# Batch 0's row maxima two pairs ahead of q, and up(2) ahead of batch 0's projections

## The chip, the cores and the metric

The kernel runs on one core of one Trainium2 chip. The metric is device time in microseconds of one execution; the kernel before took 337.28 us (median of 3 runs, 336.31 to 337.57). The profiled execution took 335.83 us.

## What is computed

Eight batches (B = 8) of 256 positions (P) with 256 features (D), float32. Two conditioned layers, one after the other.

Layer 0 is an adapter whose weights depend on the batch. `cond` is the (8, 64) condition:

```python
dWd = ((cond @ Wdd.T + bdd) * 0.1).reshape(B, 128, 256)
dWu = ((cond @ Wdu.T + bdu) * 0.1).reshape(B, 256, 128)
down = relu(x @ (Wd + dWd).T + bd)        # per batch
x = x + down @ (Wu + dWu).T + bu
```

Layer 1 is a transformer block with modulation, 16 heads of 16 features:

```python
t = silu(cond @ W_t1.T + b_t1) @ W_t2.T + b_t2
g1, b1, g2, b2, a1, a2 = split(silu(t + c_embd) @ W_c.T + b_c, 6)
h = layernorm(x) * g1 + b1                # per batch
q, k, v = split(h @ W_qkv.T + b_qkv, 3)
attn = softmax(q @ k.T / 4)               # per head, 256 x 256
x = x + ((attn @ v) @ W_o.T + b_o) * a1
h = layernorm(x) * g2 + b2
x = x + (gelu_tanh(h @ W_f1.T + b_f1) @ W_f2.T + b_f2) * a2
```

## The kernel before

The order of the work is written out by hand, as one instruction list per engine (PE, ACT, DVE, POOL) and one list of DMAs on SP's queue; semaphores tie the lists together. An engine executes its list strictly in order, so an instruction that waits holds back all behind it. Large products are split in three matmuls (high x high, high x low, low x high; `three`, L953); each operand therefore exists as a high part, written by ACT, and a low part, written by DVE or POOL.

**Stage 1, the adapter's weights** (to about 48 us). Sixteen 1 MB chunks stream in. PE multiplies each by the conditions, ACT copies (L590), PE transposes back, DVE adds the result to the base weights and writes `w_ad` for all 8 batches (`add_delta_cols`, L823). The last 64 columns come in two halves (`add_delta_half`, L833). `delta_ready` counts these additions; up(0) waits for all nine of them (L1320).

**Stage 2, the fronts** (48 to about 109 us). Each batch b goes through: `down(b)` (PE, L967), relu (ACT), `up(b)` (PE, L977, into bank 7), `x1_sum(b)` (DVE, L734; POOL's `biased(b)` must have added the bias to X before), `stats1(b)` (DVE, L739: bn_stats, bn_aggr, and the small `ve`, L719), `rstd_front(b)` (POOL, a power, L371), `norm1(b)` (DVE, L742), `h1_transpose(b)` (PE, L1005), h1T's high part and its whole on ACT (`h1T_high`, L507), its low part on POOL (`h1T_low`, L385), then `project_q`, `project_k`, `project_v` (PE, banks 0, 1, 2), whose results ACT and DVE split (`q_high`, `q_low` L747, `k_high`, `k_low` L760) or copy (`copy_v`, L528). q and k parts go out to memory (`save`, L259) and come back as stacked tiles (`stack`, L266), which is the layout that scores need.

Batch 0 is special. Its projections (`project_q_first`, `project_k_first`, `project_v_first`, L1034 to L1078) run as the weights' high and low parts become ready. The modulation's columns and rows (`conditions_columns`, `conditions_rows`, L1288, L1294) are computed between: they use banks 3 and 4, and DVE reads them after norm1(2) (L894 to L897).

PE's list from L1327: down(2), h1_transpose(0), down(3), q, k, v of batch 0, conditions_columns, h1_transpose(1), up(2), conditions_rows. Then the loop for b = 1 to 5 (L1337): h1_transpose(b+1), up(b+2), q(b), k(b), v(b), down(b+3). DVE's loop (L879) does x1_sum(b+2), stats1(b+2), q_low(b), norm1(b+2), k_low(b).

**Row maxima of batch 0.** Softmax needs each row's maximum before the scores proper. `max_pair(0, n)` (PE, L1097) computes the scores of heads n and n+1 into two banks, `row_max` (DVE, L781) reduces each bank to one column of negmax. For the later batches these pairs lie within stage 3; for batch 0 there is no earlier stage, so its eight pairs are strewn into the fronts by the table `EARLY_MAX` (L37): `{batch: {place: first head}}`. Place 0 is ahead of q, place 1 between k and v, place 2 behind down. All use banks 3 and 4, so a pair waits (`sm_read`, L1103) until both maxima of the pair before are taken. After the last pair, `negmax_transpose(0)` (L1121) runs behind q of batch 5, then ACT copies and SP writes the row into q_stack.

**Stage 3** (from about 109 us): a loop over the batches with scores, exponentials, values, output projection and MLP, then a tail.

Of the kernel before, what the change touches and what calls it, by code (L numbers as in the profile page):

```python
# [10 lines left out]
B = 8  # L11
# [23 lines left out]
FRONTS = 6  # L35

EARLY_MAX = {2: {2: 0}, 3: {0: 2, 1: 4, 2: 6}, 4: {0: 8, 1: 10, 2: 12}, 5: {0: 14}}  # L37
# [29 lines left out]
def build(nc, x_tok, x_feat, cols_in, hbd_in, ident_in, base_in, small_w, wc_in, wqkv_in, wf1_in, wdelta_in,  # L67
          wf2_in, wo_in, rows_in, bcrow_in, out):
    ctx = ExitStack()
    with ctx:  # L70
# [297 lines left out]
        def _(pool):  # L368
# [66 lines left out]
            def wqkv_low(c):  # L435
                c_ = slice(c * D, (c + 1) * D)
                low(wqkv[1][:, :, c_], wqkv_f[:, :, c_], wqkv[0][:, :, c_]).then_inc(wqkv_lo, 1)
# [9 lines left out]
            pool.wait_ge(w_hi, 3)  # L447
            wqkv_low(2)
            rstd_front(1)
            pool.wait_ge(h1_ready, 2)  # L450
            biased(2)
            pool.wait_ge(ld_rows, 16)
# [252 lines left out]
        def _(dve):  # L705
# [3 lines left out]
            def stats(b, x, ready, bn, bn_ready, mv, st_ready, ve, ve_ready):  # L709
                dve.wait_ge(ready, b + 1)  # L710
                for t in range(TT):
                    last = dve.bn_stats(bn[:, t, :], x[:, t, :])
                last.then_inc(bn_ready, 1)
                dve.wait_ge(bn_ready, b + 1)
                for t in range(TT):
                    last = dve.bn_aggr(mv[:, t, :], bn[:, t, :])
                last.then_inc(st_ready, 1)
                dve.wait_ge(st_ready, b + 1)
                dve.tensor_scalar(ve[:, :], mv[:, :, 1], EPS, None, ALU.add).then_inc(ve_ready, 1)  # L719

# [102 lines left out]
            def add_delta_cols(c0, nc_, at_):  # L823
                dve.scalar_tensor_tensor(w_ad[:, :, c0:c0 + nc_].rearrange("p b c -> p c b"),  # L824
                                         at_.rearrange("p (c b) -> p c b", b=B), DELTA_SCALE,
                                         base[:, c0:c0 + nc_].unsqueeze(2).to_broadcast([128, nc_, B]),
                                         ALU.mult, ALU.add).then_inc(delta_ready, 1)
# [5 lines left out]
            def add_delta_half(half):  # L833

                dve.wait_ge(deltaT_done, NCHUNK // 2 + half)
                add_delta_cols((NCHUNK // 2 - 1) * 64 + 32 * half, 32, PS[:, 3 - half, 0:256])
# [19 lines left out]
            add_delta_half(0)  # L856
            add_delta_half(1)
# [5 lines left out]
            norm1(0)  # L863
            dve.wait_ge(h1tr_done, 1)
# [4 lines left out]
            stats1(1)  # L869
            q_low(0)  # L870
            norm1(1)
            k_low(0)
            def early_max(b, place_):
                if place_ in EARLY_MAX.get(b, ()):
                    n = EARLY_MAX[b][place_]
                    row_max(0, n, M_BANKS[:2])
                    row_max(0, n + 1, M_BANKS[:2])

            for b in range(FRONTS):  # L879
                if b == FRONTS - 1:  # L880
                    early_max(b, 0)
                x1_sum(b + 2)
                stats1(b + 2)
                if b < FRONTS - 1:
                    early_max(b, 0)
                if b >= 1:
                    q_low(b)
                norm1(b + 2)
                early_max(b, 1)
                if b >= 1:  # L890
                    k_low(b)
                early_max(b, 2)
                if b == 0:
                    dve.wait_ge(pe_cond, 5)  # L894
                    modulation(4, M_BANKS[0])
                    dve.wait_ge(ld_wc2, 32)
                    dve.tensor_tensor(a_sb[:, :], PS[0:B, M_BANKS[1], :], a_sb[:, :], ALU.add).then_inc(dve_cond, 1)  # L897
# [54 lines left out]
        def _(pe):  # L952
# [24 lines left out]
            def up(b):  # L977
                pe.wait_ge(relu_ready, b + 1)
                if b >= 1:
                    pe.wait_ge(x1_ready, b)  # L980
                for t in range(TT):
                    m = pe.matmul(PS[:, B_UP, t * D:(t + 1) * D], downT[b % 2][:, t * 128:(t + 1) * 128],  # L982
                                  w_ad[:, b, D:2 * D], start=True, stop=True)
                m.then_inc(up_done, 1)
# [13 lines left out]

            def early_max(b, place_):
                if b == 2 and place_ == 2:  # L1000
                    pe.wait_ge(dve_cond, 4)
                if place_ in EARLY_MAX.get(b, ()):
                    max_pair(0, EARLY_MAX[b][place_], M_BANKS[:2])

# [92 lines left out]
            def max_pair(b, n, banks=M_BANKS):  # L1097
# [4 lines left out]
                if n >= len(banks) - 1:  # L1102
                    pe.wait_ge(sm_read, NH * b + n + RT - len(banks))  # L1103
# [225 lines left out]
            down(3)  # L1329
            project_q_first()  # L1330
            project_k_first()
            project_v_first()
            conditions_columns()
            h1_transpose(1)
            up(2)
            conditions_rows()
            for b in range(1, FRONTS):  # L1337
                h1_transpose(b + 1)
                up(b + 2)
                early_max(b, 0)  # L1340
                project_q(b)
                if b == FRONTS - 1:
                    negmax_transpose(0)
                project_k(b)
                early_max(b, 1)
                project_v(b)
                if b + 3 < B:
                    down(b + 3)
                early_max(b, 2)
# [167 lines left out]
```

## Time and profile before

| what | before |
|---|---|
| time of the profiled execution | 335.83 us |
| its span, first to last instruction | 334.0 us |
| median of the runs | 337.28 us |
| mean granted clock of TensorE | 0.999 |
| chain that ended last | PE 76%, DMA 8%, ACT 6%, DVE 6% |
| instructions on PE / DVE | 2644 / 418 |

The profile is one execution. Times in the trace count from the start of the span, so 1.8 us of the profiled time lie outside it. PE is TensorE's matmuls, DVE VectorE, ACT ScalarE, POOL GpSimd, SPq the DMA queue of SyncE. A row of the timeline begins with the start and the busy time of a run of like instructions; in square brackets at its end stands the engine's idle time before it and which write released it. Matmuls are pipelined, so the duration of one includes a tail beneath the next: the step from start to start is what it costs.

### The profile page before, as it was taken

How to read it: one execution, taken by the hardware profiler on the slowest of the kernel's cores; microseconds unless marked ns; L12 is line 12 of the kernel's file. 1: busy time of each engine (PE TensorE's matmuls, PEld its weight loads, DVE VectorE, ACT ScalarE, POOL GpSimd, SP SyncE). 2: the span in 40 equal slices, each digit the busy share in tenths (PEclk: the TensorE clock that was granted, in tenths of full speed). 3: DMA queues.
4: the chain of work that ended last, by engine and by line, in shares of the span. 5: the costliest groups of instructions: out<-in, count | busy, mean ns of one | idle time of the engine just before them, and what ended most of it. 6: DMA issues, size and time to landing. Idle time of an engine off the chain costs nothing.

```text
span 334.0 us, 6661 instructions
## 1 busy us (share of the span) xinstructions
PE 307.0 (92%) x2644; PEld 237.0 (71%) x2644; DVE 209.1 (63%) x418; ACT 207.5 (62%) x416; POOL 109.6 (33%) x100
## 2 busy tenths in 40 slices
PE   0698889979999899999999999999999999999996
PEld 0232237778879668769769769868977977967995
DVE  0032217676998876777686776787686787721852
ACT  0323024547666874779759759777777886886561
POOL 5000624555352450660440440331233233143220
PEclk9999999999999999999999999999999999999999
DMA  7999999959835325333043034024223201001010
GB/s 286 424 422 422 422 389 407 413 183 330 285 158 190 128 88 197 163 97 96 2 139 116 2 93 146 16 67 126 66 60 102 94 25 41 2 16 52 1 33 31
DMA packets 17743, 52.89 MB, mean 158 GB/s; under 512 B 2080, under 2 KB 4768, under 8 KB 14256
## 3 DMA queue, kind: packets, MB, share of 16 engines
q1 hardware_dynamic: 17712, 52.46, 42.9%
q8 instruction: 21, 0.34, 0.4%
q14 instruction: 10, 0.08, 0.1%
HBM read 41.82 MB, written 10.50 MB: 157 GB/s over the span
## 4 chain that ended last, share of the span: by engine, by line
PE 76%; DMA 8%; ACT 6%; DVE 6%; issue 2%; POOL 1%; SPq 1%; ACTq 0%; DVEq 0%; POOLq 0%
PE PS L958 36%; PE PS L1158 9%; PE PS L1140 7%; DMA ring<-wdelta_in 6%; PE PS L1116 5%; PE PS L1260 4%; PE PS L989 2%; DMA base<-base_in 2%; PE PS L982 2%; ACT h2T_hi L496 2%; PE PS L973 2%; PE PS L1168 2%; PE PS L996 1%; DVE negmax L784 1%; PE PS L1284 1%
## 5 line engine op out<-in xcount | busy, mean ns | idle before, releaser
L784 DVE TENSOR_REDUCE negmax<-PS 128x2 f32<-128x512 f32 x128 | 82.4, 685 | 15.3 <-PE PS L1116 12.5
L653 ACT ACTIVATE probs<-PS 128x512 f32<-128x512 f32 x128 | 69.6, 598 | 29.3 <-PE PS L1140 28.5
L371 POOL TENSOR_TENSOR rs<-ve,neghalf 128x2 f32<-128x2 f32 x16 | 13.8, 864 | 89.8 <-DVE ve L719 89.3
L958 PE MATMUL PS<-wf_hi,g_hi 128*128 128x256 f32 x128 | 38.8, 303 | 0.0
L958 PE MATMUL PS<-h2T_hi,wf_hi 128*128 128x256 f32 x124 | 38.2, 308 | 0.0
L1260 PE MATMUL PS<-ring,hbd 128*32 128x512 f32 x128 | 26.3, 697 | 10.7 <-DMA base<-base_in 10.1
L958 PE MATMUL PS<-wf_lo,g_hi 128*128 128x256 f32 x128 | 36.2, 283 | 0.0
L958 PE MATMUL PS<-wf_hi,g_lo 128*128 128x256 f32 x128 | 36.0, 282 | 0.0
L958 PE MATMUL PS<-h2T_lo,wf_hi 128*128 128x256 f32 x124 | 35.0, 282 | 0.0
L958 PE MATMUL PS<-h2T_hi,wf_lo 128*128 128x256 f32 x124 | 35.0, 282 | 0.0
L1158 PE MATMUL PS<-probs,v_all 128*32 128x256 f32 x512 | 34.3, 385 | 0.2 <-ACT probs L653 0.2
L1140 PE MATMUL PS<-q_stack,k_stack 64*128 64x256 f32 x256 | 32.1, 329 | 1.9 <-ACT probs L653 1.6
L1140 PEld LDWEIGHTS PS<-q_stack,k_stack 64*128 64x128 f32 x256 | 19.1, 184 | 15.3 <-ACT probs L653 10.2
L1116 PE MATMUL PS<-k_stack,q_stack 63*128 63x256 f32 x256 | 28.0, 297 | 1.0 <-DVE negmax L784 0.9
L569 ACT ACTIVATE gelu_f<-PS,cols 128x256 f32<-128x256 f32 x64 | 26.5, 465 | 2.6 <-PE PS L1214 2.4
L707 DVE TENSOR_TENSOR g_lo<-gelu_f,g_hi 128x512 fp32r<-128x512 f32 x32 | 22.0, 688 | 8.8 <-ACT g_hi L578 8.8
L824 DVE SCALAR_TENSOR_TENSOR w_ad<-PS,base 128x512 f32<-128x512 f32 (+1 forms) x9 | 8.4, 954 | 29.2 <-PE PS L1269 24.8
L958 PEld LDWEIGHTS PS<-wf_hi,g_hi 128*128 128x128 f32 x128 | 24.3, 190 | 3.2
L1116 PEld LDWEIGHTS PS<-k_stack,q_stack 63*128 63x128 f32 x256 | 19.5, 186 | 9.8 <-DVE negmax L784 9.3
L958 PEld LDWEIGHTS PS<-h2T_hi,wf_hi 128*128 128x128 f32 x124 | 23.5, 190 | 2.5 <-DVE negmax L784 0.9
L958 PEld LDWEIGHTS PS<-wf_lo,g_hi 128*128 128x128 f32 x128 | 24.5, 191 | 0.0
L958 PEld LDWEIGHTS PS<-wf_hi,g_lo 128*128 128x128 f32 x128 | 24.5, 191 | 0.0
(140 smaller groups left out, 670.3 us busy)
## 6 DMA issues: line engine op xcount, KB each, us to landing
ring<-wdelta_in SPq DMA_DIRECT2D x15, 1024.0 KB, 17.1
qk_scr<-qk_parts SPq DMA_DIRECT2D x7, 1024.0 KB, 4.7
q_stack<-qk_scr SPq DMA_DIRECT2D x24, 256.0 KB, 3.2
k_stack<-qk_scr SPq DMA_DIRECT2D x24, 256.0 KB, 3.4
wf_f<-wf_in SPq DMA_DIRECT2D x2, 1024.0 KB, 13.3
a<-a_scr SPq DMA_DIRECT2D x8, 256.0 KB, 3.3
out<-X SPq DMA_DIRECT2D x7, 256.0 KB, 2.6
ring<-wdelta_in SPq DMA_DIRECT2D x2, 512.0 KB, 19.6
```

The lines of the kernel that those rows point to most:

```text
L371: pool.tensor_tensor(rs[:, :], ve[:, :], neghalf[:, :], ALU.pow).then_inc(rs_ready, 1)
L496: last = act.activation(out_[:, f, :], PS[:, banks[f], 0:P], ACT.Identity, scale=mod[:, g + f, b:b + 1], bias=mod[:, beta + f, b:b + 1])
L569: last = act.activation(gelu_f[:, f, :], PS[:, f1_bank(c, m), f % 2 * P:(f % 2 + 1) * P], ACT.Gelu_apprx_tanh, bias=column(C_BF1 + f))
L653: act.activation(probs[s % 2][:, j].rearrange("p t q -> p (t q)"), bank(S_BANKS[n % 3]), ACT.Exp, scale=DH ** -0.5).then_inc(exp_done, 1)
L707: return dve.tensor_tensor(lo, x, hi.bitcast(FP32), ALU.subtract)
L784: dve.tensor_reduce(negmax[:, :, r * NE * G + e * G + g], bank2(banks[n % len(banks)]), AX.X, ALU.max, negate=True).then_inc(sm_read, 1)
L824: dve.scalar_tensor_tensor(w_ad[:, :, c0:c0 + nc_].rearrange("p b c -> p c b"), at_.rearrange("p (c b) -> p c b", b=B), DELTA_SCALE, base[ ...
L958: m = pe.matmul(out_, lhs[a], rhs[c], start=first and i == 0 and a == c == 0, stop=last and i == n - 1 and a == 1, **kw)
L1116: m = pe.matmul(PS[:, banks[(n + r) % len(banks)], t * P:(t + 1) * P], q_stack[b % 2][row:row + MROW, e, g, t * 128:(t + 1) * 128], k_stac ...
L1140: m = pe.matmul(PS[:, S_BANKS[(n + r) % 3], t * P:(t + 1) * P], k_stack[i % 2][row:row + MROW + 1, e, g, t * 128:(t + 1) * 128], q_stack[i ...
L1158: m = pe.matmul(PS[32 * j:32 * j + 32, VAL, s % 2 * P:(s % 2 + 1) * P], v_all[:, i, t, c:c + 32], probs[s % 2][:, j, t, :], start=t == 0, ...
L1260: m = pe.matmul(PS[to:to + 32, b2 % 2, :], hbd[:, k, :], data[:, k, j, :], start=k == 0, stop=k == KH - 1)
```

## The change

- `EARLY_MAX` is replaced by `AHEAD_MAX = {3: (2, 4), 4: (8, 10), 5: (14,)}` and `BEHIND_MAX = {2: 0, 3: 6, 4: 12}`. In batches 3 and 4, two pairs now stand ahead of q. The first (heads 2, 3 or 8, 9) goes into banks 1 and 2, those of k and v; the second into banks 3 and 4. None stands between k and v. The pairs behind down and the single one of batch 5 stay where they were.
- PE waits, ahead of the first of the two pairs, for k_low and copy_v of the batch before, which empty banks 1 and 2; project_k then waits for the first maximum to be taken (bank 1) and project_v for the second (bank 2). The waits of the pairs for their own banks are written out per pair.
- DVE takes the first pair's maxima between x1_sum(b+2) and stats1(b+2), the second pair's behind stats1, both ahead of q_low(b) and norm1(b+2).
- up(2) moves ahead of q of batch 0; project_v_first moves behind h1_transpose(1).
- The last two delta additions are split in batches 0 and 1 (first) and 2 to 7; up(2) waits for all eleven.
- `stats` is split in `sums` and `moments`. The sums of batch 1 are taken between norm1(0) and the reading of h1's transposes; its moments stand behind the low part of h1T(0), then norm1(1), then q_low(0), x1_sum(2), k_low(0).
- On POOL, the low part of the v weights moves behind rstd_front(1) and biased(2).

```diff
--- before.py
+++ after.py
@@ -34,7 +34,9 @@
 
 FRONTS = 6
 
-EARLY_MAX = {2: {2: 0}, 3: {0: 2, 1: 4, 2: 6}, 4: {0: 8, 1: 10, 2: 12}, 5: {0: 14}}
+
+AHEAD_MAX = {3: (2, 4), 4: (8, 10), 5: (14,)}
+BEHIND_MAX = {2: 0, 3: 6, 4: 12}
 
 
 VW = DH + 1
@@ -444,11 +446,11 @@
             pool.wait_ge(w_hi, 2)
             pool.wait_ge(h1T_lo, 1)
             wqkv_low(1)
-            pool.wait_ge(w_hi, 3)
-            wqkv_low(2)
             rstd_front(1)
             pool.wait_ge(h1_ready, 2)
             biased(2)
+            pool.wait_ge(w_hi, 3)
+            wqkv_low(2)
             pool.wait_ge(ld_rows, 16)
             for b in range(FRONTS):
                 h1T_low(b + 1)
@@ -706,17 +708,23 @@
             def cut(lo, x, hi):
                 return dve.tensor_tensor(lo, x, hi.bitcast(FP32), ALU.subtract)
 
-            def stats(b, x, ready, bn, bn_ready, mv, st_ready, ve, ve_ready):
+            def sums(b, x, ready, bn, bn_ready):
                 dve.wait_ge(ready, b + 1)
                 for t in range(TT):
                     last = dve.bn_stats(bn[:, t, :], x[:, t, :])
                 last.then_inc(bn_ready, 1)
+
+            def moments(b, bn, bn_ready, mv, st_ready, ve, ve_ready):
                 dve.wait_ge(bn_ready, b + 1)
                 for t in range(TT):
                     last = dve.bn_aggr(mv[:, t, :], bn[:, t, :])
                 last.then_inc(st_ready, 1)
                 dve.wait_ge(st_ready, b + 1)
                 dve.tensor_scalar(ve[:, :], mv[:, :, 1], EPS, None, ALU.add).then_inc(ve_ready, 1)
+
+            def stats(b, x, ready, bn, bn_ready, mv, st_ready, ve, ve_ready):
+                sums(b, x, ready, bn, bn_ready)
+                moments(b, bn, bn_ready, mv, st_ready, ve, ve_ready)
 
             def normalise(b, h, x, mv, rs, rs_ready, h_ready):
                 dve.wait_ge(rs_ready, b + 1)
@@ -820,20 +828,20 @@
                 dve.tensor_tensor(a2y[:, :, :], bank2(ACC), each_tile(a12[c % 2][:, 1, :]), ALU.mult)\
                    .then_inc(a2y_ready, 1)
 
-            def add_delta_cols(c0, nc_, at_):
-                dve.scalar_tensor_tensor(w_ad[:, :, c0:c0 + nc_].rearrange("p b c -> p c b"),
-                                         at_.rearrange("p (c b) -> p c b", b=B), DELTA_SCALE,
-                                         base[:, c0:c0 + nc_].unsqueeze(2).to_broadcast([128, nc_, B]),
+            def add_delta_cols(c0, nc_, at_, b0=0, b1=B):
+                dve.scalar_tensor_tensor(w_ad[:, b0:b1, c0:c0 + nc_].rearrange("p b c -> p c b"),
+                                         at_.rearrange("p (c b) -> p c b", b=B)[:, :, b0:b1], DELTA_SCALE,
+                                         base[:, c0:c0 + nc_].unsqueeze(2).to_broadcast([128, nc_, b1 - b0]),
                                          ALU.mult, ALU.add).then_inc(delta_ready, 1)
 
             def add_delta(n):
                 dve.wait_ge(deltaT_done, n + 1)
                 add_delta_cols(n * 64, 64, bank(2 + n % 2))
 
-            def add_delta_half(half):
+            def add_delta_half(half, b0, b1):
 
                 dve.wait_ge(deltaT_done, NCHUNK // 2 + half)
-                add_delta_cols((NCHUNK // 2 - 1) * 64 + 32 * half, 32, PS[:, 3 - half, 0:256])
+                add_delta_cols((NCHUNK // 2 - 1) * 64 + 32 * half, 32, PS[:, 3 - half, 0:256], b0, b1)
 
             def modulation(c0, at_):
                 return dve.tensor_tensor(mod[:, c0:c0 + 4, :], PS[:, at_, 0:4 * B].rearrange("p (c b) -> p c b", b=B),
@@ -853,43 +861,49 @@
             last.then_inc(dve_cond, 1)
             for n in range(2, NCHUNK // 2 - 1):
                 add_delta(n)
-            add_delta_half(0)
-            add_delta_half(1)
+            add_delta_half(0, 0, 2)
+            add_delta_half(1, 0, 2)
+            add_delta_half(0, 2, B)
+            add_delta_half(1, 2, B)
             x1_sum(0)
             stats1(0)
             x1_sum(1)
             dve.wait_ge(pe_cond, 3)
             modulation(0, 4)
             norm1(0)
+            sums(1, X[:, 1], x1_ready, bn1, bns1_ready)
             dve.wait_ge(h1tr_done, 1)
             whole_of(h1T_f, (B_H1, M_BANKS[1]), 0, M_G1, M_B1, 1).then_inc(h1T_f_ready, 1)
             dve.wait_ge(h1T_f_ready, 1)
             dve.wait_ge(h1T_hi, 1)
             cut(h1T[0][1][:, :, :], h1T_f[:, :, :], h1T[0][0][:, :, :]).then_inc(h1T_lo, 1)
-            stats1(1)
+            moments(1, bn1, bns1_ready, mv1, st1_ready, ve1, ve1_ready)
+            norm1(1)
             q_low(0)
-            norm1(1)
+            x1_sum(2)
             k_low(0)
-            def early_max(b, place_):
-                if place_ in EARLY_MAX.get(b, ()):
-                    n = EARLY_MAX[b][place_]
-                    row_max(0, n, M_BANKS[:2])
-                    row_max(0, n + 1, M_BANKS[:2])
+            def early_max(n, banks):
+                row_max(0, n, banks)
+                row_max(0, n + 1, banks)
 
             for b in range(FRONTS):
-                if b == FRONTS - 1:
-                    early_max(b, 0)
-                x1_sum(b + 2)
+                ahead = AHEAD_MAX.get(b, ())
+                if len(ahead) == 1:
+                    early_max(ahead[0], M_BANKS[:2])
+                if b >= 1:
+                    x1_sum(b + 2)
+                if len(ahead) == 2:
+                    early_max(ahead[0], (B_K, B_V))
                 stats1(b + 2)
-                if b < FRONTS - 1:
-                    early_max(b, 0)
+                if len(ahead) == 2:
+                    early_max(ahead[1], M_BANKS[:2])
                 if b >= 1:
                     q_low(b)
                 norm1(b + 2)
-                early_max(b, 1)
                 if b >= 1:
                     k_low(b)
-                early_max(b, 2)
+                if b in BEHIND_MAX:
+                    early_max(BEHIND_MAX[b], M_BANKS[:2])
                 if b == 0:
                     dve.wait_ge(pe_cond, 5)
                     modulation(4, M_BANKS[0])
@@ -978,6 +992,8 @@
                 pe.wait_ge(relu_ready, b + 1)
                 if b >= 1:
                     pe.wait_ge(x1_ready, b)
+                if b == 2:
+                    pe.wait_ge(delta_ready, NCHUNK // 2 + 3)
                 for t in range(TT):
                     m = pe.matmul(PS[:, B_UP, t * D:(t + 1) * D], downT[b % 2][:, t * 128:(t + 1) * 128],
                                   w_ad[:, b, D:2 * D], start=True, stop=True)
@@ -995,12 +1011,6 @@
                     for t in range(TT):
                         m = pe.transpose(PS[:, banks[f], t * 128:(t + 1) * 128], x[:, t, f * 128:(f + 1) * 128], ident[:, :])
                 return m
-
-            def early_max(b, place_):
-                if b == 2 and place_ == 2:
-                    pe.wait_ge(dve_cond, 4)
-                if place_ in EARLY_MAX.get(b, ()):
-                    max_pair(0, EARLY_MAX[b][place_], M_BANKS[:2])
 
             def h1_transpose(b):
                 pe.wait_ge(h1_ready, b + 1)
@@ -1099,8 +1109,13 @@
                     pe.wait_ge(stacked[b % 2], 16 * 6 * (b // 2 + 1))
                     if b >= 3:
                         pe.wait_ge(gelu_done, 4 * (b - 2))
-                if n >= len(banks) - 1:
-                    pe.wait_ge(sm_read, NH * b + n + RT - len(banks))
+                if b == 0 and n == 0:
+                    pe.wait_ge(dve_cond, 4)
+                if b == 0 and n >= 4 and banks[0] == M_BANKS[0]:
+
+                    pe.wait_ge(sm_read, n if n - 2 not in (2, 8) else n - 2)
+                if b >= 1 and n >= 2:
+                    pe.wait_ge(sm_read, NH * b + n - 1)
                 if n == 2 and b == 1:
                     pe.wait_ge(h1T_hi, B)
                     pe.wait_ge(h1T_f_ready, B)
@@ -1327,26 +1342,36 @@
             down(2)
             h1_transpose(0)
             down(3)
+            up(2)
             project_q_first()
             project_k_first()
-            project_v_first()
             conditions_columns()
             h1_transpose(1)
-            up(2)
+            project_v_first()
             conditions_rows()
             for b in range(1, FRONTS):
                 h1_transpose(b + 1)
                 up(b + 2)
-                early_max(b, 0)
+                ahead = AHEAD_MAX.get(b, ())
+                if len(ahead) == 2:
+                    pe.wait_ge(k_lo, b)
+                    pe.wait_ge(v_ready, b)
+                    max_pair(0, ahead[0], (B_K, B_V))
+                for n in ahead[-1:]:
+                    max_pair(0, n, M_BANKS[:2])
                 project_q(b)
                 if b == FRONTS - 1:
                     negmax_transpose(0)
+                if len(ahead) == 2:
+                    pe.wait_ge(sm_read, ahead[0] + 1)
                 project_k(b)
-                early_max(b, 1)
+                if len(ahead) == 2:
+                    pe.wait_ge(sm_read, ahead[0] + 2)
                 project_v(b)
                 if b + 3 < B:
                     down(b + 3)
-                early_max(b, 2)
+                if b in BEHIND_MAX:
+                    max_pair(0, BEHIND_MAX[b], M_BANKS[:2])
             pe.wait_ge(x1_ready, B)
             project_q(B - 2, ACC)
             pe.wait_ge(q_lo, FRONTS)
```

## Rows read from the trace of the kernel before

**Rows 1.** Page, part 1: busy us, share of the span, instructions, by engine.
```profile
PE 307.0 (92%) x2644; PEld 237.0 (71%) x2644; DVE 209.1 (63%) x418; ACT 207.5 (62%) x416; POOL 109.6 (33%) x100
```

**Rows 2.** Timeline of PE, 56 to 70 us: start, us, line, tiles, shape.
```profile
56.13 1.10 PE L973 MATMUL PS<-xT,w_ad 128*128 128x256 f32 x4
57.33 0.39 PE L1041 MATMUL PS<-h1T_hi,wqkv_hi 128*128 128x256 f32 x1
...
60.29 0.64 PE L1070 MATMUL PS<-wqkv_hi,h1T_hi 128*128 128x256 f32 x4
...
61.73 1.85 PE L1284 MATMUL PS<-s,wc 128*128 128x8 f32 x16
63.43 0.63 PE L989 MATMUL PS<-ident,h 128*128 128x128 f32 x4
63.90 1.03 PE L982 MATMUL PS<-w_ad,downT 128*128 128x256 f32 x4
64.86 1.88 PE L1296 MATMUL PS<-wc,s 128*8 128x512 f32 x4
69.15 0.66 PE L989 MATMUL PS<-ident,h 128*128 128x128 f32 x4 [2.40 <-DVE h L724]
```

**Rows 3.** Timeline of PE around pairs of maxima, batches 3, 4 and stage 3.
```profile
88.35 0.50 PE L1116 MATMUL PS<-k_stack,q_stack 63*128 63x256 f32 x4 [0.25 <-DVE negmax L784]
...
96.45 0.28 PE L958 MATMUL PS<-h1T_hi,wqkv_lo 128*128 128x256 f32 x1
97.35 0.50 PE L1116 MATMUL PS<-k_stack,q_stack 63*128 63x256 f32 x4 [0.62 <-DVE negmax L784]
...
119.39 0.40 PE L1116 MATMUL PS<-k_stack,q_stack 63*128 63x256 f32 x4
```

**Rows 4.** Busy time of PE, PEld, DVE, ACT, POOL; clock, DMA share, GB/s.
```profile
58.00:60.00 2.00, 2.00 (x19) 2.00 (x18) 1.54 (x7) 0.84 (x2) 1.78 (x2) 1.00 1.02 421
...
91.70:100.72 9.02, 8.40 (x62) 7.01 (x61) 8.63 (x19) 5.89 (x15) 4.55 (x4) 1.00 0.38 152
```

**Rows 5.** Timeline of POOL, 57 to 63 us.
```profile
58.22 2.54 POOL L383 TENSOR_TENSOR wqkv_lo<-wqkv_f,wqkv_hi 128x512 fp32r<-128x512 f32 x2 [1.43 <-DVE h1T_lo L707]
```

**Rows 6.** Timeline of DVE, 93 to 99 us (batch 4).
```profile
93.26 0.69 DVE L737 TENSOR_TENSOR X<-PS,X 128x512 f32<-128x512 f32 x1 [0.15 <-PE PS L982]
93.99 0.75 DVE L712 BATCH_NORM_STATS2 bn<-X 128x6 f32<-128x256 f32 x2
...
95.06 1.05 DVE L719 TENSOR_SCALAR ve<-mv 128x2 f32<-128x2 f32 x1
96.02 1.28 DVE L784 TENSOR_REDUCE negmax<-PS 128x2 f32<-128x512 f32 x2
97.22 0.86 DVE L730 SCALAR_TENSOR_TENSOR qk_parts<-PS,cols,qk_parts 128x256 fp32r<-128x256 f32 x2
98.00 0.72 DVE L724 TENSOR_SCALAR h<-X,mv,rs 128x256 f32<-128x256 f32 x2
```

**Rows 7.** Timeline of DVE, 51 to 58 us.
```profile
51.77 0.69 DVE L737 TENSOR_TENSOR X<-PS,X 128x512 f32<-128x512 f32 x1 [1.22 <-PE PS L982]
...
53.57 0.17 DVE L719 TENSOR_SCALAR ve<-mv 128x2 f32<-128x2 f32 x1
...
56.13 1.22 DVE L769 TENSOR_SCALAR h1T_f<-PS,mod 128x256 f32<-128x256 f32 x2 [0.75 <-PE PS L996]
```

**Rows 8.** Timeline of SP's DMA queue: start and time of issue.
```profile
48.31 0.36 SPq L257 DMA_DIRECT2D xT<-x_feat  x1
...
72.12 1.90 SPq L268 DMA_DIRECT2D k_stack<-qk_scr  x3
```

**Rows 9.** DMA issues, 30 to 100 us: size, median us to landing.
```profile
xT<-x_feat SPq DMA_DIRECT2D x1, 1024.0 KB, 13.1
```

**Rows 10.** Tile k_stack, 68 to 90 us: its DMAs to landing.
```profile
DMA to landing us min/median/max: 4.0/4.3/4.8
```

**Rows 11.** Timeline of POOL, 94 to 96 us.
```profile
94.80 1.29 POOL L383 TENSOR_TENSOR h1T_lo<-h1T_f,h1T_hi 128x512 fp32r<-128x512 f32 x1 [1.06 <-ACT h1T_f L487]
```

## The prediction, made before the changed kernel was run

> **What bounds the kernel now.** I read the busy shares first: PE 307.0 us of a span of 334.0, DVE 209.1 [rows 1]. The reader sees one engine nearly full and every other at two thirds or less, so a microsecond can be won only where PE stands still and the work after the hole can come forward with it. The change touches nothing after batch 5's front, so I looked for PE's holes between the last weight chunk (47 us) and the first score pair (108.76 us).
>
> The timeline of PE shows three. (a) h1_transpose(2) starts at 69.15 us after 2.40 us of idle, released by DVE's write of h [rows 2]. (b) and (c) In batch 4, project_k's last matmul starts at 96.45 us and, at 0.12 us a matmul (twelve of v in 1.44), is over at 96.57; max_pair(0, 10) starts at 97.35: a hole of 0.78 us, of which the row calls 0.62 idle, ended by DVE's negmax. In batch 3 the row of max_pair(0, 4) at 88.35 calls 0.25 idle; with the same 0.16 of modelled tail the hole is 0.41 us [rows 3]. The batch-4 loop body, 91.70 to 100.72 us, has DVE busy 8.63 of 9.02 us and PE 8.40 [rows 4]: there DVE, not PE, sets the pace. So (b) and (c) come from maxima that stand too late in DVE's list: pair 4 can't be written into banks 3 and 4 before pair 2 is read out of them.
>
> **Part 1: the first batches.** Before, PE ran q, k, v of batch 0, conditions_columns, h1_transpose(1), up(2), conditions_rows. After: up(2), q, k, conditions_columns, h1_transpose(1), v, conditions_rows.
> - up(2) ahead of q costs PE 0.96 us (63.90 to 64.86 [rows 2]). down(3) starts at 56.13 us and, with the same 0.96 of work, ends at 57.09; up(2) ends at 58.05. q started at 57.33 us, so q is late by only 0.72: 0.24 of up(2) lies in the wait for h1T_hi.
> - v leaves the way of h1_transpose(1): 61.73 - 60.29 = 1.44 us [rows 2]. Net, h1_transpose(1) comes at 63.43 + 0.72 - 1.44 = 62.71 us, 0.72 earlier.
> - From there to h1_transpose(2) runs one chain: transposes, ACT's two halves of h1T, POOL's subtraction, POOL's power, DVE's normalise, 63.43 to 69.15 = 5.72 us [rows 2]. None of it is shortened, so h1_transpose(2) comes at 62.71 + 5.72 = 68.43 us. Both v and conditions_rows now lie in this chain's shadow.
> - Is x1_sum(2) late? norm1(1) needs POOL's power, which stood behind two subtractions of 2.54 us together (58.22 to 60.76 [rows 5]); now behind one, to 59.49. DVE's small ve can't end before POOL's first subtraction does, so power runs about 59.6 to 60.3, norm1(1) 60.4 to 61.1, biased(2) to 62.5, x1_sum(2) to 63.3, k_low(0) to 64.2, stats1(2) from 64.2 to 65.5 (durations as in rows 6). Stats are needed only when POOL is through with h1T_lo; two steps of POOL and DVE and a normalise before 68.4, that is at about 66.7. Slack 1.2 us. wqkv_low(2), queued behind biased(2) on POOL, ends at 63.9; v's last third asks for it at 64.1; were it late, PE would wait in time that is idle anyway.
> - sums(1) takes 0.75 us (as at 93.99 [rows 6]) in a DVE idle stretch of 0.75 before 56.13 [rows 7]. Cost 0 to 0.1, and hidden by up(2).
> - The four delta additions instead of two: the same elements in twice the instructions. A tiny instruction costs 0.17 us (53.57 [rows 7]); two more of them, even at three times that, fit in the 1.22 us for which DVE sat idle before x1_sum(0) at 51.77 [rows 7]. Cost 0; up(0) waits for the first two only, so 0 to 0.1 gained. Without the cover it would be 0.3 to 1.0.
> - conditions_columns asks for wc's second part at 61.0 instead of 61.73. Behind that part on SP's queue stands xT's megabyte, issued at 48.3 and landed 13.1 us later [rows 8, 9], at 61.4; at 421 GB/s [rows 4] that megabyte takes 2.5 us, so wc was there by about 58.9. If this were wrong, up to the 0.72 would be lost.
> - SP: save(0) waits for k_low(0), 1.2 us later. If its landing were as late, k_stack's last DMA would be issued at 74.0 + 1.2 and land 4.8 us on [rows 8, 10], at 80.0; max_pair(0, 0) needs it at 81.9. Cost 0.
>
> Term 1: **-0.72 us** (bounds 0 and -0.8).
>
> **Part 2: the maxima.** Batches 3 and 4 now issue two pairs right after up(b+2), one in banks 1 and 2, one in banks 3 and 4, and none between k and v.
> - The holes go: -0.41 and -0.78 us.
> - Two adjacent pairs cost less than two apart: four matmuls beside another stacked pair take 0.40 us, 0.50 alone [rows 3]. -0.10 in each of two batches.
> - Can PE run through? In batch 3, with h1_transpose(4) at 0: up(5) ends at 1.45. DVE (distances from start to start in batch 4 [rows 6]): x1_sum 1.56 to 2.29, pair 2 1.20 to 3.49, stats 1.07 + about 0.1 to 4.66, pair 4 1.20 to 5.86, q_low 0.78 to 6.64, norm1(5) 0.72 to 7.36. PE's own work per batch is 9.02 - 0.78 - 0.10 = 8.1 us, so h1_transpose(5) finds h1 ready 0.7 us ahead. k_low and pair 6 follow, 0.86 + 1.20, to 9.4, before x1_sum(6) at 8.1 + 1.56 = 9.7. DVE has 7.8 us of work against PE's 8.1.
> - The added waits: project_k behind pair 2's first maximum, which ends at 2.9; PE gets there after both pairs and q's 1.44 us, at about 3.7. project_v behind the second, 3.5 against 5.2. The two pairs behind k_lo(b) and v_ready(b): k_low(3) ends at 8.2, pair 8 is due at 9.5; all of q, k and v stands behind this wait. No wait binds; slack 0.7 us or more.
> - Batch 5: maxima 12 end at about 1.35, pair 14 wants its banks at 1.45. Cost 0 to 0.1.
>
> Term 2: -0.41 - 0.78 - 0.20 = **-1.39 us** (bounds -0.4, one hole left and the rest eaten by DVE, and -1.6).
>
> **Where ve falls.** ve, 2 columns wide, took 0.17 us at 53.57 [rows 7] but 1.05 at 95.06 [rows 6], ending with POOL's subtraction that ran 94.80 to 96.09 [rows 11]. The Trainium skill ("SBUF — State Buffer", who interferes with whom) says that a tensor_scalar in a two-port mode and a GpSimd operation exclude each other for a whole instruction; by that rule, the trace agrees. By it a start of POOL's just ahead of ve would cost the whole 1.3 us in each batch (the collision rival, 336.2), against nothing where they miss each other (335.2). The change moves ve behind a pair of maxima. In batch 4 it would start at 1.56 + 0.73 + 1.20 + 1.07 = 4.56 after h1_transpose(5), and POOL's subtraction ends at 96.09 - 91.70 = 4.39. A clearance of 0.17 us; with it DVE's 8.63 shrinks to 7.8.
>
> **Sum.** -0.72 - 1.39 = -2.1 us on the profiled execution: 335.83 to 333.7. The median of the runs shown is 337.28, 1.45 above; the same subtraction gives **335.2 us**, 0.62% faster. Everything after 108.76 us moves forward as a block: it is the same program with PE at its full clock and its transfers (stacks, a12) tied to the same steps.
>
> **Rivals.**
> - *ve still collides.* If POOL's subtraction starts just ahead of ve it holds DVE 1.3 us in batches 3 and 4; norm1 then ends 1.3 - 0.7 = 0.6 late in each, and k_low and the last pair push on. For: clearance is 0.17 us. Against: 0.17 is on the safe side, and a small overlap costs only the overlap. Gain 2.1 - 1.2 = 0.9, or a little more where the last overlaps: 336.2 us.
> - *The first part gives nothing*: wc's transfer or another operand of conditions_columns lands at 61.7. For: no row shows its landing. Against: the queue's order. Gain 1.39: 335.9 us.
> - *Slower: norm1 behind four maxima.* DVE must end both pairs ahead, q_low and norm1 before PE may transpose. If maxima in banks 1 and 2 were slow because PE writes bank 0 beside them, norm1 is late by whatever exceeds 0.7 us of slack, and pair 8 holds all projections of its batch behind k_lo. Loss begins once DVE gains over 0.7 + 0.7 + 0.36 = 1.8 us of extra work a batch (the slack, half of term 2, half of term 1); at 3 us extra it is 2 x 1.2 = 2.4 us slower, 339.7. Against: a maximum takes 0.6 us with PE writing other banks already; nothing shows a threefold price.
> - *More than summed*: PE's body falls further, since each pair alone costs another array switch, up to 0.1 per batch, and pair 14's hole is absent: 334.7.
>
> **Chances.** Forecast 0.65; collision 0.12; first part nothing 0.10; slower 0.04; more 0.09. What a measurement can tell from no change is 0.5%, 1.7 us: below 335.6 is faster. The forecast is only 0.4 us beyond that line and a median wanders by about that, so two thirds of its chance counts as faster, 0.44; with "more" and a small share of the two lesser gains 0.57. Slower by over 0.5%: 0.04. Range 333.8 to 336.9: at the low end 1.3 us under the forecast for chip and median, at the high end past both lesser gains.
>
> **What would show it.** Right: h1_transpose(2) near 68.4 us; no idle of PE between project_k and project_v in batches 3 and 4; h1_transpose(6) near 98.6 instead of 100.72; the first score pair near 106.7; ve at 0.2 us in batches 3 and 4; PE's busy time about unchanged. Wrong: an idle stretch before h1_transpose(5) or (6) released by DVE's h; PE waiting in project_k on a maximum; h1_transpose(1) released by a DMA; or a first score pair 2 us earlier with the end not moved, the time lost in the stage after.

## The result

The changed kernel took 333.38 us (median of 4, 332.97 to 334.56) against 337.31 before (median of 4): ratio 0.9895, interval 0.9861 to 0.9929. Run again beside twelve executions of before it took 333.09 against 337.37 us: ratio 0.9878, interval 0.9855 to 0.9900. So it is faster by 1.2%, 4.3 us; I had forecast 2.1 us, 335.2, and a range down to 333.8 only. The direction and the places were right, the size was not.

The timeline of PE of the kernel after, batch 0's stretch (its weight stream began later, at 11.34 instead of 10.08 us, so down(0) is at 49.71 instead of 48.12 and this execution, 334.56 us, is the slowest of the four; compare distances, not times):

```profile
57.68 1.10 PE L987 MATMUL PS<-xT,w_ad 128*128 128x256 f32 x4 [0.18 <-ACT downT L485]
58.62 1.03 PE L998 MATMUL PS<-w_ad,downT 128*128 128x256 f32 x4
59.30 0.47 PE L1051 MATMUL PS<-h1T_hi,wqkv_hi 128*128 128x256 f32 x1
...
62.35 1.85 PE L1299 MATMUL PS<-s,wc 128*128 128x8 f32 x16
64.06 0.63 PE L1005 MATMUL PS<-ident,h 128*128 128x128 f32 x4
...
66.06 1.88 PE L1311 MATMUL PS<-wc,s 128*8 128x512 f32 x4
69.63 0.66 PE L1005 MATMUL PS<-ident,h 128*128 128x128 f32 x4 [1.69 <-DVE h L732]
```

Against [rows 2]: h1_transpose(1) 14.35 us after down(0), it was 15.31; h1_transpose(2) 19.92, it was 21.03; the idle before it 1.69 us, it was 2.40. The loop bodies of batches 3 and 4, from h1_transpose(b+1) to the next, as stretches of busy time (same columns as [rows 4], where the second took 9.02). Batch 3's before:

```profile
83.08:91.70 8.62, 8.37 (x62) 6.99 (x60) 8.24 (x18) 5.26 (x13) 3.28 (x3) 1.00 0.82 293
```

Both after:

```profile
83.56:91.50 7.94, 7.94 (x63) 6.90 (x61) 7.59 (x18) 5.27 (x13) 2.65 (x3) 1.00 0.84 307
91.50:99.43 7.93, 7.93 (x63) 6.89 (x61) 7.65 (x19) 5.88 (x15) 4.55 (x5) 1.00 0.60 226
```

PE is busy for the whole of both: the holes of [rows 3] are gone. DVE's list in batch 4, against [rows 6]:

```profile
93.67 1.28 DVE L792 TENSOR_REDUCE negmax<-PS 128x2 f32<-128x512 f32 x2
94.86 0.74 DVE L714 BATCH_NORM_STATS2 bn<-X 128x6 f32<-128x256 f32 x2
95.64 0.25 DVE L720 BATCH_NORM_AGGREGATE mv<-bn 128x2 f32<-128x6 f32 x2
95.92 0.17 DVE L723 TENSOR_SCALAR ve<-mv 128x2 f32<-128x2 f32 x1
96.00 1.28 DVE L792 TENSOR_REDUCE negmax<-PS 128x2 f32<-128x512 f32 x2
```

The first pair's maxima stand ahead of the statistics, and ve takes 0.17 us where it took 1.05. From down(0) to the first score pair it is 57.76 us, it was 60.64, and to the end of the span 283.09, it was 285.88. So one execution against one is 2.8 us faster. The medians say 4.3. Of the 4.3 us, my terms lacked 0.7 us that these two traces show, and some 1.4 us that their comparison doesn't show.

### The profile page after: what moved, and what is told of

Same layout as the page of the kernel before. It is cut to its first block, busy times and chain, and to the rows that moved or that the text cites. A ratio compares the mean times of both kernels' runs of the same rounds, so it can differ in the third digit from the quotient of the medians.

```text
span 332.8 us, 6669 instructions
## 1 busy us (share of the span) xinstructions
PE 305.2 (92%) x2644; PEld 237.1 (71%) x2644; DVE 207.7 (62%) x420; ACT 207.2 (62%) x416; POOL 109.5 (33%) x100
## 4 chain that ended last, share of the span: by engine, by line
PE 75%; DMA 11%; ACT 6%; DVE 3%; issue 2%; SPq 1%; POOL 1%; DVEq 0%; ACTq 0%; POOLq 0%
PE PS L972 38%; PE PS L1173 9%; PE PS L1155 7%; DMA ring<-wdelta_in 6%; PE PS L1131 5%; PE PS L1275 3%; DMA wqkv_f<-wqkv_in 3%; DMA base<-base_in 2%; PE PS L1005 2%; ACT h2T_hi L498 2%; PE PS L1183 2%; PE PS L998 2%; PE PS L987 1%; ACT probs L655 1%; PE PS L1012 1%
## 5 line engine op out<-in xcount | busy, mean ns | idle before, releaser
L832 DVE SCALAR_TENSOR_TENSOR w_ad<-PS,base 128x512 f32<-128x512 f32 (+2 forms) x11 | 8.6, 815 | 29.5 <-PE PS L1284 26.3
## 6 DMA issues: line engine op xcount, KB each, us to landing
ring<-wdelta_in SPq DMA_DIRECT2D x2, 512.0 KB, 20.1
```

The costliest lines, as they stand in the source:

```text
L832: dve.scalar_tensor_tensor(w_ad[:, b0:b1, c0:c0 + nc_].rearrange("p b c -> p c b"), at_.rearrange("p (c b) -> p c b", b=B)[:, :, b0:b1], D ...
```

## The experiments

All distances are from down(0)'s start; "h1tr(n)" is h1_transpose(n), "body" the loop body of batch 3 or 4. Each kernel ran beside before on the same chip. Where two changed kernels are set against each other they ran on different chips in part; before's median was 337.26 to 337.37 us on all of them.

**again**: the changed kernel, unchanged.

> The changed kernel once more, against the kernel before on one chip. Theory A (the change is worth what the trace shows between down(0) and the first score pair, 60.64 us before and 57.76 after, and the rest of the 3.9 us of the medians is the start of the weight stream, which wanders from run to run): first score pair 57.8 +- 0.2 us after down(0), time 2.6 to 3.1 us under before, ratio 0.991 to 0.992. Theory B (something outside the fronts also got faster by 1 us): the same 57.8, but 3.7 to 4.1 us under before, ratio 0.988 to 0.989.

Measured: 333.09 us (six executions, 332.71 to 333.67), 4.28 under before; distances as in the first profile (57.74 to the score pair). The trace is theory A's, the time is a little over theory B's. Neither stands as stated: the missing 1.4 us is in neither trace. The executions of before tell where it was. Its twelve lie in two groups, four from 335.82 to 336.37 and eight from 337.23 to 338.33; the profiled one (335.83) belongs to the lower, the median to the upper. In the later comparisons too: over all four, 36 of 61 executions of before took over 337 us (337.15 to 338.56), the other 25 took 335.67 to 336.76. The changed kernel's ten lie from 332.71 to 334.56 without such a gap.

**part1**: the maxima back in their old places. **part2**: only the maxima moved. **pe_order**: part1 without DVE's and POOL's edits, but with the split additions. The diff shows part2's list of PE; its first batches on DVE and POOL and its delta additions are those of before too.

```diff
# part1, the table that DVE's and PE's loops go by
-AHEAD_MAX = {3: (2, 4), 4: (8, 10), 5: (14,)}
-BEHIND_MAX = {2: 0, 3: 6, 4: 12}
+EARLY_MAX = {2: {2: 0}, 3: {0: 2, 1: 4, 2: 6}, 4: {0: 8, 1: 10, 2: 12}, 5: {0: 14}}
# part2, PE
-            up(2)
             project_q_first()
             project_k_first()
+            project_v_first()
             conditions_columns()
             h1_transpose(1)
-            project_v_first()
+            up(2)
```

> Only the first batches' edits; the maxima stand where they stood before. Theory A: h1_transpose(2) 19.9 us after down(0) (before 21.03), the loop bodies of batches 3 and 4 as before (8.6 and 9.0 us, with the holes between k and v); total 1.0 to 1.2 us under before. If the holes depend on where the first part puts DVE's work, the bodies differ by over 0.2 us.

> Only the maxima moved; the first batches' orders as before. Theory A: h1_transpose(2) 21.0 us after down(0) as before; bodies of batches 3 and 4 7.9 us each instead of 8.62 and 9.02; total 1.7 to 1.9 us under before. My forecast's term was 1.39; the surplus is the switch of array tiling, which would show as two adjacent pairs in 0.67 us and none between k and v.

> Of the first part only PE's order (up(2) ahead of q, v behind h1_transpose(1)) with the split additions; DVE's and POOL's orders as before, maxima as before. If DVE's and POOL's edits only keep slack, h1_transpose(2) comes 19.9 to 20.1 us after down(0), 1.0 us under before. If they carry part of the gain (ve and POOL's power behind it), it comes at 20.4 or later.

Measured: part1 335.11 us, 2.3 under before (ratio 0.9933, 0.9914 to 0.9953); h1tr(2) at 19.89, bodies 8.62 and 9.00. part2 335.54 us, 1.8 under (0.9944, 0.9920 to 0.9969); h1tr(2) at 21.04, bodies 7.93 and 7.93. pe_order 334.93 us (0.993, 0.9911 to 0.995); h1tr(2) at 20.05. In the traces the parts are independent, and PE's order with the split additions brings 0.98 of the first part's 1.14 us; the rest, 0.15 to 0.16, is POOL's power following its subtraction at once because ve is no longer late (in pe_order ve ends 0.02 us behind the subtraction, in part1 0.25 us before it begins). But part1's and pe_order's times are over a microsecond better than their traces, and part2's executions lie in two groups like before's: 334.06 and 334.30, and five from 335.54 to 335.95. Its profile fell in the upper one, and there the cause stands. Timeline of PE of part2:

```profile
68.99 0.66 PE L998 MATMUL PS<-ident,h 128*128 128x128 f32 x4 [2.40 <-DVE h L732]
69.48 1.82 PE L991 MATMUL PS<-w_ad,downT 128*128 128x256 f32 x4
70.74 0.77 PE L967 MATMUL PS<-h1T_hi,wqkv_hi 128*128 128x256 f32 x1
71.31 0.41 PE L967 MATMUL PS<-h1T_lo,wqkv_hi 128*128 128x256 f32 x1
71.53 0.41 PE L967 MATMUL PS<-h1T_hi,wqkv_lo 128*128 128x256 f32 x1
...
73.01 0.28 PE L967 MATMUL PS<-h1T_hi,wqkv_hi 128*128 128x256 f32 x1
73.13 0.28 PE L967 MATMUL PS<-h1T_lo,wqkv_hi 128*128 128x256 f32 x1
```

and the busy time of its stretches (the third number from the right is the granted clock):

```profile
66.00:69.00 3.00, 0.60 (x3) 0.01 (x1) 2.04 (x8) 0.80 (x3) 1.96 (x2) 1.00 0.71 300
69.00:70.00 1.00, 1.00 (x6) 0.91 (x7) 0.62 (x2) 0.32 (x1) 0.99 (x1) 0.79 0.04 16
70.00:71.00 1.00, 1.00 (x5) 0.81 (x3) 0.00 (x0) 1.00 (x3) 0.28 (x1) 0.50 0.00 0
71.00:72.00 1.00, 1.00 (x6) 0.91 (x6) 0.66 (x1) 0.62 (x2) 0.31 (x1) 0.50 0.60 68
72.00:73.00 1.00, 1.00 (x6) 1.00 (x6) 0.93 (x5) 0.00 (x0) 0.98 (x1) 0.51 1.00 373
73.00:74.00 1.00, 1.00 (x11) 1.00 (x10) 0.27 (x3) 0.43 (x2) 0.62 (x1) 1.00 0.92 256
```

After the 2.40 us of idle the granted clock is 0.50, which is 1.2 GHz instead of 2.4, from some 69.6 to 73.0 us: the matmuls start 0.21 us apart instead of 0.12, up(3) takes 1.82 us instead of 1.03. h1tr(3) comes 8.12 us after h1tr(2) instead of 6.54: 1.58 us lost. The profile of before happened to catch an execution without it; none of before's upper group was profiled, so for these the drop is inferred from part2, which has the same first batches and idle, and from the next run. The Trainium skill ("TensorE: Matmul & The Clock Gate", Part 1) says that the window in which TensorE's activity is watched is free-running, so that the same kernel runs a different number of matmuls at the lower clock from run to run. The two groups agree with it; no run here shows what decides which executions meet the drop.

The mean granted clock of an execution doesn't tell its group. All 36 of the upper group have at most 0.995, but so have 20 of the 25 lower ones. A drop can fall where it costs little: in pe_order's trace it lies in the weight stream, from some 16.7 to 20.1 us. Down(0) starts there 38.33 us after the first weight matmul; without such a drop it was 38.16 (part1) and 38.36 (again). Where it lies in before's lower group no profile shows.

```profile
18.00:19.00 1.00, 1.00 (x8) 0.00 (x0) 0.00 (x0) 0.00 (x0) 0.00 (x0) 0.50 0.98 410
```

**fill**: before, with the idle filled. **v_ahead**: the changed kernel with more idle.

```diff
# fill
             conditions_rows()
+            pe.wait_ge(q_lo, 1)
+            keep_busy(B_Q, 8)
# v_ahead
             project_k_first()
+            project_v_first()
             conditions_columns()
             h1_transpose(1)
-            project_v_first()
```

> The kernel before with eight dummy matmuls (0.12 us each) behind conditions_rows, so that PE stands idle 1.4 us instead of 2.40 before h1_transpose(2). Nothing else moves. Its executions so far lie in two groups, near 335.9 and near 337.4 us. Theory C (after the 2.40 us of idle the granted clock falls to half in most executions, for some 3.5 us, at a cost of 1.5 us): all executions of this kernel lie near 335.9, the upper group is gone, median 1.3 to 1.5 us under before, ratio 0.996. Rival (the two groups come from the start of the weight stream): two groups as before, ratio 1.000.

> The changed kernel with v of batch 0 ahead of conditions_columns and h1_transpose(1) again: h1_transpose(2) 1.44 us later, 21.35 us after down(0), and PE idle about 3.2 us before it. Theory C: the granted clock falls in nearly every execution, and the time is 1.44 + 1.5 = 2.9 to 3.1 us over the changed kernel's 333.1, near 336.1. Rival (no clock effect): 1.44 over, 334.5, in one group.

Measured: fill 335.92 us, ten executions from 335.69 to 336.34 and two at 336.77 and 336.78, none over 337; ratio 0.9967 (0.9950 to 0.9985). The two have a mean granted clock of 1.00, so their extra 0.9 us is not the clock's. Eight matmuls whose results nobody reads make the kernel 1.35 us faster. Its timeline, and the stretch after it:

```profile
67.09 1.21 PE L1131 MATMUL PS<-wqkv_hi 128*128 128x256 f32 x8
69.58 0.66 PE L989 MATMUL PS<-ident,h 128*128 128x128 f32 x4 [1.27 <-DVE h L724]
```

```profile
70.00:71.00 1.00, 1.00 (x8) 0.90 (x6) 0.21 (x1) 0.72 (x2) 0.88 (x1) 1.00 0.00 0
71.00:72.00 1.00, 1.00 (x10) 1.00 (x9) 0.82 (x2) 1.00 (x3) 0.00 (x0) 1.00 0.07 8
```

h1tr(2) still comes at 21.07 and the score pair at 60.68 (before 60.64): against before's profile nothing moved, and what is gone is the upper group. The rival (the weight stream's start) falls as the cause of the groups. The stream's start does wander (first weight matmul at 9.82 to 11.34 us in these profiles), but the profiles of before, lower group, and of part2, upper group, have it at 10.08 and 10.09.

v_ahead 338.10 us, nine executions from 337.80 to 338.89 and three from 336.25 to 336.67; the median is 5.0 over the changed kernel where I expected about 3. Its h1tr(1) came at 17.68 us, not 15.8, since v's last third waited 1.66 us for POOL's wqkv_low(2), which the change puts late. In the fronts of its trace the clock is at 0.50 twice, from some 65.6 to 69.0 us and from 72.5 to 75.9; the idle stretches before them (1.66 and 1.93 us) ended at 63.32 and 71.62 us. (A third drop, 17.9 to 24.7 us, lies in the weight stream; down(0) starts at 47.93.) Timeline of PE:

```profile
71.62 0.66 PE L1005 MATMUL PS<-ident,h 128*128 128x128 f32 x4 [1.93 <-DVE h L732]
72.12 1.58 PE L998 MATMUL PS<-w_ad,downT 128*128 128x256 f32 x4
...
79.71 0.60 PE L1005 MATMUL PS<-ident,h 128*128 128x128 f32 x4
```

h1tr(3) comes 8.09 us after h1tr(2) instead of 6.54: 1.55 us, as in part2. The rest of the excess is that h1tr(2) came 3.77 us later and not 1.44. So the price of the drop is confirmed, the sum of the expectation isn't, and idle of under 2 us can be followed by the lower clock too. It need not be: 1.69 us in the traces of after, again, part1, stats_first and apart, and 1.85 us in pe_order's, were not.

**part2_fill**: part2 with fill's two lines.

> Only the maxima moved (as part2), with the eight dummy matmuls of fill behind conditions_rows. part2 lay in two groups, near 334.2 (2 executions) and near 335.7 (5). Theory C: one group near 334.1, that is fill's 335.9 less the 1.78 us of the two loop bodies; granted clock full throughout; bodies of batches 3 and 4 7.93 us. The four parts then add up: 337.3 - 1.4 (clock) - 1.8 (maxima) - 1.1 (first batches) = 333.0. Rival (the clock's cost and the maxima's gain overlap): over 334.6.

Measured: 334.15 us, one group (333.86 to 334.84), bodies 7.93: 3.11 under before, against 1.35 + 1.77 = 3.12 summed. With the first batches the account closes: clock 1.35 (fill's median) + maxima 1.77 + first batches 1.11 (both from the traces) = 4.23 us of 4.28.

**stats_first** and **apart**: two ways to place the same pairs.

```diff
# stats_first, DVE
+                stats1(b + 2)
                 if len(ahead) == 2:
                     early_max(ahead[0], (B_K, B_V))
-                stats1(b + 2)
# apart, PE: the pair in banks 3, 4 between k and v
-                for n in ahead[-1:]:
-                    max_pair(0, n, M_BANKS[:2])
+                if len(ahead) == 1:
+                    max_pair(0, ahead[0], M_BANKS[:2])
...
+                    max_pair(0, ahead[1], M_BANKS[:2])
                     pe.wait_ge(sm_read, ahead[0] + 2)
                 project_v(b)
```

> The changed kernel with DVE's stats1(b+2) ahead of the first pair's maxima in batches 3 and 4. The first maximum is then late by stats and by ve, which meets POOL's subtraction again: ve 0.6 to 1.0 us instead of 0.17. project_k waits for the first maximum: bodies of batches 3 and 4 8.8 to 9.3 us instead of 7.93, a hole ahead of project_k of about 1 us released by negmax; 1.8 to 2.5 us over the changed kernel's 333.1. If bank 1's maximum has more slack than I think, under 0.5 us over.

> The changed kernel with the second pair (banks 3 and 4) back between k and v, where its banks are free; no wait should bind. If the surplus of the maxima's term is the switch of array tiling around a lone pair, the bodies of batches 3 and 4 are 8.1 to 8.2 us instead of 7.93 without any idle of PE, and the time is 0.3 to 0.5 us over 333.1. If the surplus came from the holes themselves, bodies 7.93 and no difference.

Measured: stats_first 335.76 us, 2.7 over the changed kernel, bodies 9.03 and 9.41, both a little more than expected. Timelines of PE and of DVE in batch 4:

```profile
96.17 0.39 PE L972 MATMUL PS<-h1T_hi,wqkv_hi 128*128 128x256 f32 x1 [1.23 <-DVE negmax L792]
```

```profile
94.48 1.05 DVE L723 TENSOR_SCALAR ve<-mv 128x2 f32<-128x2 f32 x1
95.44 2.47 DVE L792 TENSOR_REDUCE negmax<-PS 128x2 f32<-128x512 f32 x4
```

ve is 1.05 us again, and project_k stands 1.23 us before bank 1 is read. The first maximum starts 2.14 us later in the body than in the changed kernel: 1.07 of it are the statistics, 0.96 ve (0.88 of them its collision). The order of DVE's list is worth 2.6 us in the traces (score pair at 60.32 against 57.74): with the maxima behind the statistics, two pairs ahead of q are no better than the old places (part1, 335.11).

apart 334.68 us, 1.6 over where I expected 0.3 to 0.5; bodies 8.31 and 8.32 without idle:

```profile
82.68:90.99 8.31, 8.31 (x62) 7.01 (x60) 7.07 (x17) 5.15 (x13) 2.02 (x3) 1.00 0.78 293
90.99:99.31 8.32, 8.32 (x63) 7.02 (x61) 7.57 (x19) 5.89 (x15) 4.52 (x5) 1.00 0.62 227
```

A pair alone among matmuls of the full array costs 0.38 us more than one beside another: more than the 0.17 to 0.27 I expected. So of the 1.77 us that the maxima's part brings, the holes are 1.01 (8.62 - 8.31 and 9.02 - 8.32) and the adjacency 0.76. Its trace is 1.24 us over; the other 0.47 came a body later (8.94 us instead of 8.47), which my expectation left out: max_pair(0, 14) idles 0.40 us for the maxima before it.

**up_behind**, **power_first_k**, **tight**: toward a better version.

```diff
# up_behind, PE
-            up(2)
             project_q_first()
...
             h1_transpose(1)
+            up(2)
             project_v_first()
# power_first_k and tight, DVE
             x1_sum(2)
+            stats1(2)
             k_low(0)
# POOL; the lines marked * in tight alone, which waits for the rows behind the loop
*-            pool.wait_ge(ld_rows, 16)
             for b in range(FRONTS):
+                if b == 0:
+                    rstd_front(2)
*+                    pool.wait_ge(h1_ready, 3)
                 h1T_low(b + 1)
-                rstd_front(b + 2)
+                if b >= 1:
+                    rstd_front(b + 2)
```

> The changed kernel with up(2) behind h1_transpose(1), ahead of v, instead of ahead of q. If up(2) ahead of q costs its 0.70 us on the chain to h1_transpose(1) and buys nothing, h1_transpose(1) comes 0.7 us earlier (13.65 after down(0)) and h1_transpose(2) 0.4 to 0.7 earlier, near 332.6. If x1_sum(2) and its stats then come too late for POOL's power (they would end near POOL's subtraction), the gain is 0 to 0.2.

> The changed kernel with POOL's power for batch 2 ahead of its subtraction for batch 1, and stats1(2) ahead of k_low(0) on DVE. If the chain ACT, POOL subtraction, POOL power, normalise is what sets h1_transpose(2), and conditions_rows and v are only in its shadow, h1_transpose(2) comes 18.0 to 18.4 us after down(0) instead of 19.9 (next bound: conditions_rows' end), PE idle under 0.5 us, time 1.5 to 1.9 us under the changed kernel, near 331.4. If something else sets it, 333.1.

> power_first_k with its two new limits taken away: POOL waits for the rows' transfer only where it needs them, and its subtraction h1T_lo(1) waits until norm1(2) is written, so that it doesn't hold DVE (norm1(2) took 1.59 us beside it, 0.73 alone). Norm1(2) then ends about 1.2 us earlier and conditions_rows' end is the next limit: h1_transpose(2) 18.1 to 18.4 us after down(0) instead of 19.05, PE idle under 0.3 us, time 0.6 to 0.9 us under power_first_k's 332.0. If conditions_rows, relu(3) or the later h1T_lo(1) binds instead, under 0.3 us of gain.

Measured: up_behind 332.76 us; h1tr(1) at 13.71, h1tr(2) at 19.55. So up(2) ahead of q is a small loss in itself: 0.36 us at h1tr(2), just short of the 0.4 to 0.7 expected. The medians, 0.3 us apart, don't decide it. power_first_k 331.98 us, 1.1 under the changed kernel instead of 1.5 to 1.9; h1tr(2) at 19.05, short of 18.0 to 18.4. Its timelines of POOL and DVE show two new limits:

```profile
64.64 0.70 POOL L373 TENSOR_TENSOR rs<-ve,neghalf 128x2 f32<-128x2 f32 x1 [1.25 <-DMA rows<-rows_in]
65.31 1.26 POOL L385 TENSOR_TENSOR h1T_lo<-h1T_f,h1T_hi 128x512 fp32r<-128x512 f32 x1
```

```profile
65.45 1.59 DVE L735 TENSOR_SCALAR h<-X,mv,rs 128x256 f32<-128x256 f32 x2 [0.45 <-POOL rs L373]
```

POOL waited for the rows' transfer, which it needs only later, and its subtraction then held DVE's normalise: 1.59 us for 0.73. tight removes both (h 0.74 us):

```profile
66.03 1.27 POOL L385 TENSOR_TENSOR h1T_lo<-h1T_f,h1T_hi 128x512 fp32r<-128x512 f32 x1 [0.93 <-DVE h L736]
```

h1tr(2) at 18.12 with no idle of PE, and from down(0) to the end 281.24 us, 1.84 less than the changed kernel and 0.91 less than power_first_k. Its time is 331.78 us (four executions, 331.19 to 332.33; expected 331.1 to 331.4), ratio to before 0.9833 (0.9804 to 0.9863). It beats the kernel before clearly and is 1.3 us under the changed kernel's 333.09; that it beats power_first_k shows in the trace, the medians (0.2 us apart) don't decide it.

## Why the prediction was wrong, step by step

- **The sum, from the profile to the median: the step that failed.** I found the median 1.45 us above the profiled execution and carried that over ("the same subtraction"), and wrote that all ran with "PE at its full clock". The profiled execution did. Most of the timed ones, by their times, ran about 3.4 us at half clock behind the very idle stretch (a) that the first part shortens; part2's trace shows these 3.4 us behind the same idle. That is 1.35 us of gain outside my sum, and the larger part of the reason why 333.4 lay under my low end, 333.8; the other is terms 1 and 2, together 0.77 us too small. (The low end was 1.4 us under the forecast, not 1.3.) The sign was there to be asked about: three runs of 336.31, 337.28, 337.57 against a profile of 335.83.
- **Term 1, 0.72 us, measured 1.11.** up(2) costs 0.68 us ahead of q (58.62 to 59.30), where I took 0.96 from a row with other matmuls behind it; h1_transpose(1) came 0.96 earlier instead of 0.72. The chain behind it, which I held rigid at 5.72 us, took 5.57: with ve done in time, POOL's power starts at once. The size was wrong, the path right.
- **Term 2, 1.39 us, measured 1.77.** The holes were 1.01 where I said 1.19, as part of the gap around a lone pair is its own cost; the adjacency, 0.20 in my sum, is 0.76. PE's busy time I had called about unchanged; it fell from 307.0 to 305.2 us, and in the two bodies from 8.37 and 8.40 to 7.94 and 7.93.
- **That no wait binds** held: no idle in either body. h1 was written 0.7 us ahead of h1_transpose(5), bank 1's maximum about 0.7 us ahead of project_k; stats_first shows the price when it isn't.
- **v and conditions_rows in the shadow, wc's transfer, sums(1)** held; with the split additions 0.18 us were gained at h1_transpose(0), of which PE's wait for relu(2), 0.18 us ahead of down(3), left 0.04.
- **The rivals.** ve's collision did not happen, but by less than I thought: ve starts at 95.92 us, POOL's subtraction ran 94.59 to 95.88. "The first part gives nothing" and "slower" fell. "More than summed" named the array switch, at well under its size: up to 0.1 a batch, where 0.38 was measured. The clock was in none of them.

## To carry to other kernels

Compare the time of the profiled execution with those of all timed ones before subtracting from it: where the times fall in two groups, a profile shows one of them, and the other may hold the largest term. An idle stretch of TensorE can cost more than itself, when the work behind it runs at half clock; shortening it, or filling it with matmuls, takes that price away even where nothing comes earlier. Here small stacked matmul groups were cheaper side by side, and the place of one tiny instruction in an in-order list decided whether it took 0.17 us or waited out another engine's long instruction, 1.05.

## What the chip showed that I had not expected

- The granted clock at 0.50 for about 3.4 us after idle of 2.40 us, seen in part2's trace and not in before's, and in 36 of 61 executions of before by their times; in v_ahead after 1.66 and 1.93 us; not after 1.69 us in five traces nor after 1.85 in pe_order's. The length of the idle alone does not decide it; what else does was not tried.
- In the weight stream a drop of the same kind cost nothing that the start of down(0) shows (38.33 us after the first weight matmul in pe_order, 38.16 and 38.36 without one).
- A lone group of four 63-row matmuls costs 0.38 us over one beside its like.
- A 2-column tensor_scalar on DVE takes 0.17 us, or until a tensor_tensor that POOL began before it has ended (1.05 in stats_first), and the two of 256 columns of a normalise 0.73 or 1.59. The Trainium skill ("SBUF — State Buffer", Who interferes with whom) says that a tensor_scalar in a two-port mode and a GpSimd operation exclude each other for a whole instruction; the rows agree.
